# Moving a 128x512 product per query chunk from GpSimd to VectorE in a softmax attention

### What is the reference?

```python
q = jnp.einsum('bsm,hmd->bshd', x, W_Q) + b_Q
k = jnp.einsum('bsm,hmd->bshd', x, W_K) + b_K
v = jnp.einsum('bsm,hmd->bshd', x, W_V) + b_V
scores = jnp.einsum('bqhd,bkhd->bhqk', q, k) / jnp.sqrt(jnp.float32(D_HEAD))
scores = jnp.where(causal, scores, jnp.float32(-jnp.inf))
pattern = jax.nn.softmax(scores, axis=-1)
z = jnp.einsum('bhqk,bkhd->bqhd', pattern, v)
attn_out = jnp.einsum('bqhd,hdm->bqm', z, W_O) + b_O
...
x = x + s * g      # s = attn_out, g = silu(ffn)
```

### What was edited?

The multiplication `z * inv` of chunks 0 to 30 leaves GpSimd and is done by VectorE, right behind the reciprocal of the same chunk. VectorE waits until its reciprocal has been written and until `z` has been copied; it no longer waits for the product of the chunk before. GpSimd loses the product and its waits. The mix on TensorE waits for the same semaphore as before.

```diff
@@ GpSimd
-            def scale(g):
-                wait_freed(pool, ("total", g, None))
-                pool.wait_ge(z_copied, g + 1)
-                nc.gpsimd.tensor_tensor(z[:, g % 2, :], z[:, g % 2, :], inv[:, :], ALU.mult).then_inc(scaled, 1)
-
             for s, (hp, qc, kt) in enumerate(STEP):
-                if s % PER == 0 and s // PER - 2 in ENDS:
-                    scale(ENDS.index(s // PER - 2))
                 g = hp * NC + qc
                 q0 = first_column(qc, kt)
                 sums = acc[:, g % 2, :, q0:C]
@@ VectorE
-            def invert(g):
+            def scale(g):
                 unit = ("total", g, None)
-                if g:
-
-                    dve.wait_ge(scaled, g)
                 wait_filled(dve, unit)
                 free(nc.vector.reciprocal(inv[:, :], banks_of(unit)[0]), unit, 0)
+                wait_freed(dve, unit)
+                dve.wait_ge(z_copied, g + 1)
+                nc.vector.tensor_tensor(z[:, g % 2, :], z[:, g % 2, :], inv[:, :], ALU.mult).then_inc(scaled, 1)
@@ VectorE, take
                 elif kind == "total":
-                    invert(hp)
+                    scale(hp)
```

### What did one profiled run look like?

One profiled execution on the slowest core, in us unless ns is written; L12 is line 12 of the kernel. 1 busy time (PEld: TensorE's weight loads), 2 busy tenths in 40 slices (PEclk: granted clock), 3 DMA queues, 4 the chain that ended last, 5 costly groups with the idle time before them and its releaser, 6 DMA issues. The chain is left out here.

```text
span 1353.4 us, 26655 instructions
## 1 busy us (share of the span) xinstructions
PE 1288.5 (95%) x9860; PEld 677.0 (50%) x9860; DVE 979.9 (72%) x1755; ACT 790.8 (58%) x1417; POOL 732.6 (54%) x560
## 2 busy tenths in 40 slices
PE   6878999999999999989999999999999999999997
PEld 3753222222222237655556656566665655655654
DVE  7666888888888876776766676766666766667767
ACT  5485777877887776544455445455454444544443
POOL 4201070100100113567988888888888888788881
PEclk9798999999999999999999999999999999999999
DMA  1432220000000000000000000000000000000000
GB/s 37 161 119 81 102 64 1 1 1 1 2 1 1 2 1 1 1 1 1 1 1 1 1 1 1 1 1 1 1 2 0 2 1 1 1 1 1 1 17 16
DMA packets 18171, 21.56 MB, mean 16 GB/s; under 512 B 7784, under 2 KB 15872, under 8 KB 16512
## 3 DMA queue, kind: packets, MB, share of 16 engines
q1 hardware_dynamic: 18048, 19.88, 4.6%
HBM read 14.63 MB, written 5.24 MB: 15 GB/s over the span
## 5 line engine op out<-in xcount | busy, mean ns | idle before, releaser
L1592 POOL TENSOR_TENSOR acc<-acc,prob 128x1024 f32<-128x1024 f32 (+3 forms) x250 | 493.0, 1972 | 51.6 <-ACT prob L1914 15.2
L2045 DVE TENSOR_REDUCE part_max<-psum 128x1 f32<-128x512 f32 (+3 forms) x640 | 353.9, 603 | 157.6 <-PE psum L1634 83.5
L1914 ACT ACTIVATE prob<-psum 128x1024 f32<-128x1024 f32 (+3 forms) x274 | 242.9, 899 | 262.7 <-PE psum L1695 235.6
L695 DVE TENSOR_SCALAR w<-psum 128x512 f32<-128x512 f32 x472 | 304.5, 686 | 59.5 <-PE psum L544 46.9
L644 ACT ACTIVATE w<-psum 128x512 f32<-128x512 f32 x552 | 293.9, 601 | 81.8 <-PE psum L544 81.5
L1714 PE MATMUL psum<-prob,v_both 128*64 128x512 f32 (+3 forms) x1280 | 250.2, 532 | 0.6 <-POOL prob L1553 0.6
L564 PE MATMUL psum<-w,v_cols 128*32 128x512 f32 x1536 | 204.2, 604 | 0.0
L1714 PEld LDWEIGHTS psum<-prob,v_both 128*64 128x64 f32 x1280 | 87.6, 137 | 147.9 <-issue 137.9
L1692 PE MATMUL psum<-q_rows,k_lo 64*128 64x512 f32 (+3 forms) x640 | 122.3, 363 | 0.0
L1695 PE MATMUL psum<-max_rows,ones_r 64*128 64x512 f32 (+3 forms) x640 | 121.7, 361 | 0.0
L544 PEld LDWEIGHTS psum<-q_rows,k_rows 32*128 32x128 f32 x768 | 40.2, 181 | 154.0 <-ACT w L644 148.1
(11 more groups left out here) (325 smaller groups left out, 1759.3 us busy)
## 6 DMA issues: line engine op xcount, KB each, us to landing
q_rows<-q_dram SPq DMA_DIRECT2D x12, 256.0 KB
k_rows<-k_dram SPq DMA_DIRECT2D x3, 1024.0 KB
x<-in_L_attn_x SPq DMA_DIRECT2D x4, 256.0 KB, 4.1
mask<-in_L_ffn_attention_mask SPq DMA_DIRECT2D x1, 1024.0 KB, 5.9
q_dram<-x_high SPq DMA_DIRECT2D x1, 1024.0 KB, 7.0
q_dram<-x_low SPq DMA_DIRECT2D x1, 1024.0 KB, 6.4
k_dram<-q_rows SPq DMA_DIRECT2D x1, 1024.0 KB, 8.6
k_dram<-k_rows SPq DMA_DIRECT2D x1, 1024.0 KB, 6.2
```

The costliest lines, as they stand in the source:

```text
L695: nc.vector.tensor_scalar(w[:, s % WR, 2 * m + 1, :], pair_bank[n % RING][1], 0.0, None, ALU.max)\
L1592: nc.gpsimd.tensor_tensor(sums, sums, prob[:, s % PR, :, q0:C], ALU.add).then_inc(summed, 1)
L1914: last = nc.scalar.activation(prob[:, s % PR, :, q0:C], sh.psum[:, first:first + 2, q0:C], ACT.Exp, scale=SCALE)
L2045: free(nc.vector.tensor_reduce(part_max[:, m, i, c:c + 1], src[m][:, 0:cols], AX_X, ALU.max), unit, m)
```

### What were the times without the change?

| | |
|---|---|
| median of 3 runs | 1355.32 us (1353.01 to 1355.68) |
| the profiled execution | 1355.32 us, span 1353.4 us |
| granted TensorE clock, mean | 0.991 |
| TensorE busy | 1288.5 us (95%) |
| VectorE busy | 979.9 us (72%) |
| ScalarE busy | 790.8 us (58%) |
| GpSimd busy | 732.6 us (54%) |

### Did it help?

Run time went up by 1.2%.

The changed kernel takes 1371.94 us (median of 4 runs, 1370.56 to 1372.12), the kernel before 1355.50 us beside it: a ratio of 1.0121, with a 95% interval from 1.0103 to 1.0139. It is slower by 1.2%. The profiled execution has a span of 1370.8 us against 1353.4 us, 17.4 us more.

A forecast was written before the change was run, and what follows sets the result against it. The prediction took TensorE to bound layer 1's attention: thirty stalls of 1.0 us make 30 us, about 20 us after smaller stalls and absorbed waits, with GpSimd's relief worth at most 1.4 us. Forecast 1374 us, range 1356 to 1391.

The forecast's parts named there:

- The prediction's starting point: Attention of layer 1: TensorE is the bound, busy nine tenths or more of every slice, with few, short waits late on.
- The relief of GpSimd gives nothing back: GpSimd loses 31 multiplications of 1.29 us, 40 us in all; worth 1.4 us at most, at the kernel's end.
- A product of two SBUF operands waits for a running GpSimd addition: On VectorE, behind each reciprocal: the product awaits GpSimd's addition, 1.9 us each instead of 0.69 us, about 59 us more.
- A halt of about 1.0 us in each of thirty chunks: TensorE's second scores wait for the first reduction's bank: about 1.0 us per chunk, 30 us; nearer 0.4 us before two tiles.
- The estimate of about 20 us after allowances: Whole kernel: 30 us of stalls, less for chunks where only two tiles follow and for absorbed small waits, leaves about 20 us.
- the 3.35 us reciprocal just fits behind the weighing block: One chunk before the change: VectorE's reciprocal ends at 828.04, the first tile to be reduced is ready at 828.38.
- The forecast of the other side: Products between GpSimd additions take 0.69 us, hidden by 0.34 us slack and seven banks: 1353 us; chances 0.06 faster, 0.10 same.

### Why was the prediction right, and which of its terms were mis-sized?

**The cause.** The change costs time because the product holds VectorE between the reciprocal and the next reduction of row maxima, so that TensorE finds that tile's PSUM bank not yet free when it comes round the ring. From 560 us on, TensorE's halts that end with a row-maximum reduction grew from 3.9 to 22.2 us, and the whole profiled span grew by 17.4 us. With the product left out altogether the kernel took 1355.21 us, against 1354.32 us for the kernel before beside it (ratio 1.0004, 0.9995 to 1.0014). The prediction's starting point held: TensorE bounds this part. It read TensorE as busy in nine tenths or more of every slice there; the last slice is at seven tenths, and nothing hangs on it.

**The relief of GpSimd gives nothing back: right.** The prediction put it at 1.4 us at most, since TensorE hardly waited for GpSimd. GpSimd had 39.5 us less to do in the kernel without the product, and the time did not move; TensorE's one long wait for GpSimd at the end was still 1.3 us there, against 1.4 us. With the product on VectorE and a product of the same size kept on GpSimd the kernel took 1373.60 us (ratio 1.0141, 1.0125 to 1.0156), not measurably apart from the changed kernel's 1.0121. The saved time turned into waiting on GpSimd. The page's groups of its causal masking, before and after the change, with the idle time in front of it at the end of the line:

```profile
L1553 POOL TENSOR_SCALAR_AFFINE_SELECT prob<-prob 128x256 f32<-128x256 f32 x128 | 53.2, 422 | 69.9 <-ACT prob L1914 60.3
```

```profile
L1553 POOL TENSOR_SCALAR_AFFINE_SELECT prob<-prob 128x256 f32<-128x256 f32 x128 | 53.3, 422 | 98.9 <-ACT prob L1907 87.7
```

**A product of two SBUF operands waits for a running GpSimd addition: right as a mechanism, its size too large.** The prediction took 1.9 us for every one of the 31 products, 59 us together, because GpSimd would be adding at nearly every one of these moments. They took 37.0 us together, 1.19 us on average: 13 of them the bare 0.69 us, the other 18 from 1.31 to 1.85 us. The work in this loop repeats, so the products meet GpSimd at the same few places of its pattern each time, and in those 13 cases it was idle there, waiting for exponentials. A share of busy time says little about which of those places a new instruction meets. With the second operand read from PSUM every product took 0.69 us and the kernel 1360.39 us (ratio 1.0043, 1.0028 to 1.0058). So of the 1.21% about two thirds, 0.78%, was the wait for GpSimd, and the product's own length the rest.

**A halt of about 1.0 us in each of thirty chunks: wrong chunk by chunk, nearly right in the sum.** The prediction worked out one chunk and gave its price to all but those that only two tiles follow; that chunk halted for 0.82 us, mostly because TensorE came back to that bank 1.52 us behind the reciprocal's end, where it was 1.36 us in the kernel before. The four chunks of a pair of heads differ. From the changed kernel's trace of two pairs of heads in a row (765 to 965 us) come halts of 0.96, none, 0.39 and 0.82 us, and then 1.66, none, 0.45 and 0.82 us. The kernel before had 0.23 us in the first chunk of each and none elsewhere. That is 4.64 us more over two of the eight pairs, and four times that is 18.6 us, against the 17.4 us by which the profiled span grew. The estimate of about 20 us after allowances landed close because the dearer first chunk and the free second one offset each other. That its sum came out so near the measured 16 us was in part luck.

**The step that was missed: not every weighing block hides the reciprocal.** The prediction saw that the 3.35 us reciprocal just fits behind the weighing block (TensorE's multiplication of the exponentials by the values), but only in a chunk whose block takes 3.60 us. That block in the kernel before:

```profile
824.29 3.60 PE L1714 MATMUL psum<-prob,v_both 128*64 128x512 f32 x16
```

Behind the other kind, whose block works on the narrow tiles of the diagonal, it does not. The changed kernel's chunk at 768 us, TensorE's block, VectorE and TensorE's halt:

```profile
768.16 2.32 PE L1707 MATMUL psum<-prob,v_both 128*64 128x512 f32 x16
768.37 3.36 DVE L2051 RECIPROCAL inv<-psum 128x512 f32<-128x512 f32 x1 [1.95 <-PE psum L1651]
771.77 0.69 DVE L2054 TENSOR_TENSOR z<-z,inv 128x512 f32<-128x512 f32 x1
773.20 0.50 PE L1685 MATMUL psum<-q_rows,k_rows 64*128 64x512 f32 x2 [0.96 <-DVE part_max L2038]
```

Here the kernel before halted for 0.23 us already, so that the slack was gone. A product of 0.69 us made it 0.96 us, one of 1.39 us (in the next pair) 1.66 us: each microsecond of product is about a microsecond of halt. The halt at this place in the kernel before, and the changed kernel's in the next pair:

```profile
768.67 0.50 PE L1692 MATMUL psum<-q_rows,k_rows 64*128 64x512 f32 x2 [0.23 <-DVE part_max L2045]
```

```profile
874.03 0.50 PE L1685 MATMUL psum<-q_rows,k_hi 64*128 64x512 f32 x2 [1.66 <-DVE part_max L2038]
```

In two of the three chunks of a pair behind a long block about 1 us was free (a product of 1.83 us made a halt of 0.82 us, one of 1.31 us a halt of 0.39 us); the third had more, and two products of 0.69 us made no halt in it. The first 0.69 us costs no halt in any of the three, from the second pair on. A second product of 0.69 us, added to the kernel whose product reads PSUM, cost 15.4 us (1375.78 against 1360.39 us). The price is a matter of slack at one place, and not of VectorE's load, which is 74% in both.

**The forecast of the other side: rightly kept as the minor case, and wrong in its own time.** It said that with products of 0.69 us the kernel would take 1353 us. With all 31 products at 0.69 us it took 1360.39 us, against 1354.32 us for the kernel before beside it. Even then each of the seven chunks whose reciprocal comes behind a short block halts for 0.72 us more, 5.0 us together. In the first pair of heads, the stretch from the second to the third reciprocal grew from 31.1 to 31.5 us, with 1.5 us of halts for the reduction that the kernel before did not have. And there was no relief of GpSimd to win.

### What carries over to other kernels?

Moving work off an engine that the bound engine never waits for wins nothing; what counts is what the receiving engine holds up right behind the new instruction, so measure the slack there in each kind of iteration, not in one. Compare the slack (idle time of the receiving engine, plus the time until the ring of buffers comes round) with the new instruction's length: here the work was free up to it, and beyond it each microsecond was paid nearly in full. For an elementwise product on VectorE beside a busy GpSimd, try one operand in PSUM: here that gave all 31 products the same 0.69 us and took away two thirds of the loss.

### What did the runs show of the hardware?

A 128x512 float32 product on VectorE took 0.69 us with one operand in PSUM in all 31 cases, whatever GpSimd did. With both operands in SBUF it took 0.69 to 1.85 us, by when in a GpSimd addition of up to 2.4 us it came; all 18 products that came during one ended 0.55 us after it. The 128x512 reciprocal took as long to PSUM as to SBUF (104.2 against 103.9 us for 31), so that leaving its result in PSUM cost next to nothing in itself.
